# Second gate's logits of three batches made by GpSimd and VectorE instead of TensorE, with one context buffer

**Trace summary.** How to read it: one execution, slowest core, us unless ns; L and a number is a source line. 1 busy time by engine, 2 the same in 40 slices (tenths; PEclk the granted TensorE clock), 3 DMA queues, 4 the chain that set the end, 5 groups by cost and what they waited for, 6 DMA issues and landing times.

```text
span 2984.9 us, 75805 instructions
## 1 busy us (share of the span) xinstructions
PE 2836.4 (95%) x32180; PEld 1818.0 (61%) x32180; DVE 1670.7 (56%) x3922; ACT 1169.5 (39%) x2019; POOL 470.0 (16%) x331
## 2 busy tenths in 40 slices
PE   6999999999999499996999999999999999999978
PEld 5787878777777377774444454544545445454458
DVE  4676767676666222223566546665466654656532
ACT  3343434333433100003555535555355553555422
POOL 1333333334433301110000000000000000000012
PEclk9999999999999799998999999999999999999979
DMA  4333332323332322204000001000010000000214
GB/s 122 75 71 78 67 65 48 64 49 70 60 67 49 124 80 89 88 17 115 1 1 1 1 1 43 1 8 6 1 43 1 5 2 1 29 1 2 71 44 162
DMA packets 356991, 135.79 MB, mean 45 GB/s; under 512 B 286553, under 2 KB 344772, under 8 KB 356656
## 3 DMA queue, kind: packets, MB, share of 16 engines
q1 hardware_dynamic: 337776, 98.85, 14.8%
q10 hardware_dynamic: 13120, 20.97, 2.1%
q0 software_dynamic: 5760, 11.12, 1.1%
HBM read 79.58 MB, written 55.28 MB: 45 GB/s over the span
## 4 chain that ended last, share of the span: by engine, by line
PE 53%; DVE 1%; DMA 0%; ACT 0%; issue 0%; POOLq 0%; POOL 0%; DVEq 0%; ACTq 0%
PE at_ring L1894 17%; PE at_mix L1931 16%; PE at_ring L1850 9%; PE at_ring L1857 4%; PE at_ring L1863 4%; PE m_bank L1264 1%; PE m_bank L1276 1%; PE at_ring L1836 0%; PE at_ring L1829 0%; PE at_ring L1823 0%; DMA at_x_ln<-x 0%; PE m_bank L1250 0%; ACT m_hid L1189 0%; DVE at_row L1631 0%; DVE at_bn L1590 0%
## 5 line engine op out<-in xcount | busy, mean ns | idle before, releaser
L1514 ACT ACTIVATE at_E<-at_ring,at_ntop 128x1024 f32<-128x1024 f32 x512 | 571.0, 1115 | 722.4 <-DVE at_ntop L1613 722.3
L1613 DVE TENSOR_REDUCE at_ntop<-at_ring 128x1 f32<-128x1024 f32 x512 | 603.1, 1220 | 245.4 <-PE at_ring L1894 245.4
L1894 PE MATMUL at_ring<-m_rows,at_K 64*128 64x512 f32 x2048 | 510.3, 617 | 3.0 <-ACT at_E L1514 2.6
L1931 PE MATMUL at_mix<-at_E,at_Vs 128*64 128x512 f32 x2048 | 495.9, 605 | 0.0
L1894 PEld LDWEIGHTS at_ring<-m_rows,at_K 64*128 64x128 f32 x2048 | 176.7, 186 | 331.1 <-issue 167.4
L1850 PEld LDWEIGHTS at_ring<-m_w,m_w 128*128 128x128 f32 x1016 | 174.3, 191 | 203.7 <-issue 189.7
L1850 PE MATMUL at_ring<-m_w,m_w 128*128 128x256 f32 x1016 | 288.3, 407 | 0.6 <-ACT m_w L1496 0.6
L1931 PEld LDWEIGHTS at_mix<-at_E,at_Vs 128*64 128x64 f32 x2048 | 124.2, 136 | 181.2 <-issue 156.8
L1620 DVE RECIPROCAL at_rsum<-at_esum 128x2 f32<-128x2 f32 x256 | 42.2, 165 | 273.2 <-ACT at_E L1514 268.9
L486 ACT ACTIVATE dl_Y<-dl_low 128x1024 f32<-128x1024 f32 x32 | 32.8, 1025 | 348.9 <-PE dl_low L786 348.9
L1857 PEld LDWEIGHTS at_ring<-m_w,m_w 128*128 128x128 f32 x1016 | 148.8, 191 | 10.4
(11 more groups left out here) (222 smaller groups left out, 4052.8 us busy)
## 6 DMA issues: line engine op xcount, KB each, us to landing
dl_g_blocks<-dl_G SPq DMA_DIRECT2D x64, 256.0 KB, 4.0
m_w<-L_ffn_W ACTq DMA_DIRECT2D x10, 1024.0 KB, 6.4
m_w<-L_ffn_w ACTq DMA_DIRECT2D x10, 1024.0 KB, 6.4
dl_t_blocks<-dl_TB SPq DMA_DIRECT2D x32, 256.0 KB, 2.2
slots<-dl_empty SPq DMA_DIRECT2D x25, 260.0 KB, 2.9
m_w<-L_ffn_W SPq DMA_DIRECT2D x6, 1024.0 KB, 10.2
m_w<-L_ffn_w SPq DMA_DIRECT2D x6, 1024.0 KB, 9.4
m_rows<-slots SPq DMA_DIRECT2D x8, 650.0 KB, 4.2
```

Source lines behind the costliest of these rows:

```text
L1514: act.activation(E[:, i], ring[(2 * g + h) % 3][:].rearrange("p i s -> p (i s)"), ACT.Exp, bias=ntop[:, i:i + 1], accum_out=esum[:, i:i + ...
L1613: dve.tensor_reduce(ntop[:, i:i + 1], ring[(2 * g + h) % 3][:].rearrange("p i s -> p (i s)"), AX.X, ALU.max, negate=True).then_inc(ntop_ok, 1)
L1894: last = pe.matmul(ring[(2 * g + h) % 3][:, q], K[HEAD[h], n % 2, t * P:(t + 1) * P], Q[HEAD[h], n % 2, q * 512:(q + 1) * 512], start=True ...
L1931: last = pe.matmul(mix[HEAD[h], q], Vs[:, i], E[:, i, q * 512:(q + 1) * 512], start=(t == 0), stop=(t == TB - 1))
```

**Old kernel.**

| what | value |
|---|---|
| median of 3 runs | 2991.15 us (2988.02 to 2993.56) |
| the profiled execution: time, span | 2986.71 us, 2984.9 us |
| mean granted TensorE clock | 0.978 |
| busy: TensorE, VectorE, ScalarE, GpSimd | 95%, 56%, 39%, 16% of the span |
| attention loop, from the first context copy to the last | 1432.0 to 2858.3 us |
| idle time of TensorE before its score products in the loop | 3.0 us in all |
| the two scalings of the values in an undisturbed step | 0.42 us |

**Computes.**

```python
x = x + _L0_attn_ref(_layernorm(x, axis=-1), L0_attn_Wq, ...)     # delta rule, 16 heads
x = x + _L0_ffn_ref(_layernorm(x, axis=-1), L0_ffn_Wr, ...)       # 8 experts
x = x + _L1_attn_ref(_layernorm(x, axis=-1), L1_attn_q_w, ...)
x = x + _L1_ffn_ref(_layernorm(x, axis=-1), L1_ffn_gate_w, ...)

def _L1_attn_ref(x, q_w, q_b, k_w, k_b, v_w, v_b, l_w, l_b):
    q = jnp.einsum('bsd,hpd->bhsp', x, q_w) + q_b
    k = jnp.einsum('bsd,hpd->bhsp', x, k_w) + k_b
    v = jnp.einsum('bsd,hpd->bhsp', x, v_w) + v_b
    scores = jnp.einsum('bhqp,bhkp->bhqk', q, k) / jnp.sqrt(jnp.float32(P))
    attn = jax.nn.softmax(scores, axis=2)
    ctx = jnp.einsum('bhqk,bhkp->bqhp', attn, v)
    concat = ctx.reshape(ctx.shape[0], ctx.shape[1], H * P)
    return concat @ l_w.T + l_b

def _L1_ffn_ref(inputs, gate_w, gate_b, w1, b1, w2, b2):
    tokens = inputs.reshape(-1, D)
    logits = tokens @ gate_w + gate_b
    probs = jax.nn.softmax(logits, axis=-1)
    expert_idx = jnp.argmax(probs, axis=-1)
    ...
```

**Modification.** For the first three batches the logits of a tile are made as one elementwise product of the normalised tile with the gate (a copy of the 256 x 8 gate is held in every partition, 2,048 numbers) on GpSimd. Three halving sums on GpSimd take it down to 32 x 8, and one reduction on VectorE makes the last sum. There is one buffer for the partial sums. This is done over the steps of pairs 3 and 4 of the following batch, one tile in two steps. The transposes, the copies of them and the logit products of TensorE are left for the last batch only. The context of a batch has one buffer instead of two. The turning of the next batch's tokens, its normalising and the routing of the batch before come one pair later. The left-out hunks only renumber waits.

```diff
@@ -1290,11 +1290,13 @@
     CH = S // 4
-    TURN, STATS, NORM = 5, 3, 4
-    M_STATS, M_NORM, M_TURN, M_ROUTE = 1, 2, 3, 5
+    TURN, STATS, NORM = 6, 3, 5
+    M_STATS, M_NORM, M_GATE, M_ROUTE = 1, 2, 3, 6
+    PARTS = 32
     NX, M_COLS = 4, 512 - 2 * TB * E_N
@@ -1333,7 +1335,9 @@
         Vs = sb("Vs", [P, 4, DH])
-        CT = sb("CT", [P, 2, HP, S])
+        CT = sb("CT", [P, HP, S])
+        gate = sb("gate", [P, D, E_N])
+        parts = sb("parts", [P, D, E_N])
         wr = sb("wr", [P, KD, E_N])
@@ -1360,6 +1364,7 @@
             sem, ("m_stats", "m_moments", "m_std_ok", "m_rstd_ok", "xm_ok", "mt_ps", "mt_ok", "lg_ps", "lg_ok"))
+        gate_ok, folded, summed = map(sem, ("gate_ok", "folded", "summed"))
         chain, shift_ok, ex_ok, hot_ok, cn_ps, cn_ok, slot_ok = map(
@@ -1389,20 +1394,16 @@
-        def routing(g):
-
+        def counted(g):
             n, t = g // TB, g % TB
-            b, a = n // HP - 1, n % HP
-            if b < 0:
-                return None, None, None
-            turned = (b, t) if a == M_TURN else None
-            logits = None
-            if a == M_TURN and t > 0:
-                logits = (b, t - 1)
-            if a == M_TURN + 1 and t == 0:
-                logits = (b, TB - 1)
-            return turned, logits, b if a == M_ROUTE and t == 3 else None
+            return n // HP - 1 if n >= HP and n % HP == M_ROUTE and t == 3 else None
+
+        def gated(g):
+
+            n, t = g // TB, g % TB
+            i = (n % HP - M_GATE) * TB + t
+            return (n // HP - 1, i // 2) if n >= HP and 0 <= i < 2 * TB and i % 2 == 1 else None
@@ -1429,6 +1430,8 @@
             sp.dma_start(wr[:], Wr.rearrange("(k p) n -> p k n", p=P)).then_inc(gate_in, 16)
+            sp.dma_start(gate[:].rearrange("p d e -> p (d e)"),
+                         Wr.rearrange("d e -> (d e)").unsqueeze(0).broadcast_to([P, D * E_N])).then_inc(gate_in, 16)
             sp.dma_start(bias_r[:], br.unsqueeze(0).broadcast_to([P, E_N])).then_inc(gate_in, 16)
@@ -1474,6 +1477,27 @@
+            folds = [0]
+
+            def fold(ins):
+                folds[0] += 1
+                ins.then_inc(folded, 1)
+                pool.wait_ge(folded, folds[0])
+
+            def gate_tile(b, t):
+                at = TB * b + t
+                if at == 0:
+                    pool.wait_ge(gate_in, 64)
+                pool.wait_ge(xm_ok, at + 1)
+                since(pool, summed, at)
+                pool.tensor_tensor(parts[:], xn[:, t].unsqueeze(2).broadcast_to([P, D, E_N]), gate[:],
+                                   ALU.mult).then_inc(gate_ok, 1)
+                pool.wait_ge(gate_ok, at + 1)
+                n = D // 2
+                while n >= PARTS:
+                    fold(pool.tensor_tensor(parts[:, 0:n], parts[:, 0:n], parts[:, n:2 * n], ALU.add))
+                    n //= 2
+
@@ -1481,6 +1505,8 @@
                 if b > 0:
+                    for t in range(TB):
+                        gate_tile(b - 1, t)
                     send(b - 1)
@@ -1516,8 +1542,8 @@
                 act.wait_ge(c_ps, TB * (n + 1))
-                since(act, o_ps, TB * (n // HP - 1))
-                act.activation(CT[:, (n // HP) % 2, n % HP], mix[:].rearrange("p i s -> p (i s)"), ACT.Copy
+                since(act, o_ps, TB * (n // HP))
+                act.activation(CT[:, n % HP], mix[:].rearrange("p i s -> p (i s)"), ACT.Copy
                                ).then_inc(ct_ok, 1)
@@ -1527,10 +1553,9 @@
             def keep_m_turned(b, j, ps):
-                at = TB * b + j
-                act.wait_ge(mt_ps, at + 1)
-                since(act, lg_ps, at - NX + 1)
-                act.activation(m_xT[:, at % NX], ps.rearrange("p (k t) -> p k t", k=KD), ACT.Copy).then_inc(mt_ok, 1)
+                act.wait_ge(mt_ps, j + 1)
+                since(act, lg_ps, j - NX + 1)
+                act.activation(m_xT[:, j % NX], ps.rearrange("p (k t) -> p k t", k=KD), ACT.Copy).then_inc(mt_ok, 1)
@@ -1551,17 +1576,12 @@
                 turned, output = side(g)
-                m_turned, _, _ = routing(g)
                 if turned:
                     act.wait_ge(xT_ps, TB * turned[0] + t + 1)
-                if m_turned:
-                    act.wait_ge(mt_ps, TB * m_turned[0] + t + 1)
                 if n + 1 < NP:
...
                     keep_turned(*turned, spare(g)[:, 0, CH:CH + KD * P])
-                if m_turned:
-                    keep_m_turned(*m_turned, spare(g)[:, 0, CH:CH + KD * P])
                 if g + 1 < NG:
@@ -1598,7 +1618,7 @@
                 since(dve, xT_ps, TB * b)
-                since(dve, mt_ps, TB * (b - 1))
+                since(dve, gate_ok, TB * (b - 1))
                 dve.tensor_scalar(xn[:, j], x_ln[:, j], mv[:, j, 0:1], rstd[:, j:j + 1],
@@ -1649,9 +1669,20 @@
+            def sum_logits(b, t):
+                at = TB * b + t
+                folds = (D // PARTS).bit_length() - 1
+                dve.wait_ge(folded, folds * (at + 1))
+                dve.tensor_reduce(logit[:, t], parts[:, 0:PARTS].rearrange("p d e -> p e d"), AX.X, ALU.add
+                                  ).then_inc(summed, 1)
+
+            def add_bias(b):
+                dve.wait_ge(summed, TB * (b + 1))
+                step(dve.tensor_tensor(logit[:], logit[:], bias_r[:].unsqueeze(1).broadcast_to([P, TB, E_N]), ALU.add))
+
             def keep_logits(b, first, n, ps):
-                dve.wait_ge(lg_ps, TB * b + first + n)
-                dve.tensor_tensor(logit[:, first:first + n] if n == 1 else logit[:, 0:n],
+                dve.wait_ge(lg_ps, first + n)
+                dve.tensor_tensor(logit[:, 0:n],
                                   ps.rearrange("p (t e) -> p t e", e=E_N),
@@ -1742,19 +1773,17 @@
                 turned, output = side(g)
-                _, m_logits, m_count = routing(g)
+                m_count = counted(g)
                 if output:
                     dve.wait_ge(o_ps, output_tiles(g))
-                if m_logits:
-                    dve.wait_ge(lg_ps, TB * m_logits[0] + m_logits[1] + 1)
                 if m_count is not None:
...
                     add_residual(output[0], output[1], output_tiles(g), spare(g)[:, 1, P:P + D])
-                if m_logits:
-                    keep_logits(*m_logits, 1, spare(g)[:, 1, M_COLS:M_COLS + E_N])
+                if gated(g):
+                    sum_logits(*gated(g))
                 if m_count is not None:
@@ -1766,7 +1795,8 @@
                     if a == M_ROUTE and t == 0:
-                        shift(b - 1, TB * b)
+                        add_bias(b - 1)
+                        shift(b - 1, 0)
                     if a == M_ROUTE and t == 1:
@@ -1830,10 +1860,9 @@
             def m_logits(b, j, ps):
-                at = TB * b + j
-                pe.wait_ge(mt_ok, at + 1)
+                pe.wait_ge(mt_ok, j + 1)
                 for k in range(KD):
-                    last = pe.matmul(ps, m_xT[:, at % NX, k], wr[:, k], start=(k == 0), stop=(k == KD - 1))
+                    last = pe.matmul(ps, m_xT[:, j % NX, k], wr[:, k], start=(k == 0), stop=(k == KD - 1))
                 last.then_inc(lg_ps, 1)
@@ -1860,7 +1889,7 @@
                 for a in pairs:
-                    last = pe.matmul(ps, CT[:, b % 2, a, j * P:(j + 1) * P], wo[:, a],
+                    last = pe.matmul(ps, CT[:, a, j * P:(j + 1) * P], wo[:, a],
                                      start=(a == pairs[0]), stop=(a == pairs[-1]))
@@ -1877,13 +1906,8 @@
                         pe.wait_ge(y_ok, output_tiles(g - 2))
-                    m_turned, m_logit, m_count = routing(g - 2)
-                    if m_turned:
-                        pe.wait_ge(mt_ok, TB * m_turned[0] + m_turned[1] + 1)
-                    if m_logit:
-                        pe.wait_ge(lg_ok, TB * m_logit[0] + m_logit[1] + 1)
-                    if m_count is not None:
-                        pe.wait_ge(cn_ok, m_count + 1)
+                    if counted(g - 2) is not None:
+                        pe.wait_ge(cn_ok, counted(g - 2) + 1)
                 else:
@@ -1899,7 +1923,7 @@
                 turned, made = side(g)
-                m_turned, m_logit, m_count = routing(g)
+                m_count = counted(g)
                 if n + 1 == NP and not made:
@@ -1908,15 +1932,11 @@
                         turn(*turned, spare(g)[:, 0, CH:CH + KD * P])
-                    if m_turned:
-                        m_turn(*m_turned, spare(g)[:, 0, CH:CH + KD * P])
                     values(n + 1, t, spare(g)[:, 1, 0:P]).then_inc(v_ps, 1)
...
                     output(b, j, pairs, spare(g)[:, 1, P:P + D]).then_inc(o_ps, 1)
-                if m_logit:
-                    m_logits(*m_logit, spare(g)[:, 1, M_COLS:M_COLS + E_N])
                 if m_count is not None:
```

More of the change, by code:

```diff
@@ L1457, in _ @@
             sp.wait_ge(stored, 16 * B)
-            sp.wait_ge(gate_in, 48)
+            sp.wait_ge(gate_in, 64)
         @block.gpsimd
@@ L1669, in shift @@
```

(6 more changed lines are left out.)

**Predicted.** The prediction took attention to be bound by TensorE and summed 2991 - 21 (removed work) + 41 (late scaling) + 8 (sums between scalings) = 3019 us, slower by 0.9%, with a range of 2984 to 3072 us.

**Effect.** The edit cost 0.7% of the run time.

The changed kernel took 3011.84 us (median of 4 runs, 3009.42 to 3017.75), the kernel before beside it 2991.02 us: a ratio of 1.007, with a 95% interval of 1.0057 to 1.0082. It is slower by 20.8 us.

The account below looks back on a forecast made before the run.

Parts of the forecast that it names:

- TensorE bounds the loop: Attention loop: TensorE is the bound, as its score products wait only 3.0 us in all for others.
- The removed work is worth 21.4 us: TensorE: two transposes and two logit products fewer per tile for 24 tiles save 9.2 + 12.2 = 21.4 us.
- GpSimd keeps up: GpSimd: product, three sums and handshakes take about 9 us per tile, under the two steps of 5.3 us given.
- The product takes as long as the bias addition, 4.55 us: GpSimd: multiplying 2,048 elements per tile takes the bias addition's 4.55 us; the sums take 2.3, 1.1 and 0.6 us.
- The scaling is blocked until the product's end: VectorE's two scalings of the values, 0.42 us undisturbed, wait until GpSimd's running instruction ends, near 2560.0 instead of 2556.7.
- It is 3.3 us late and TensorE loses 1.7 us per tile, 41 us: Scaling 3.3 us late, less 0.7 us VectorE and 0.9 us ScalarE slack: TensorE loses 1.7 us per tile, 41 for 24.
- 8 us for sums that slip between the two scalings: A GpSimd sum slipping between a step's two scalings costs 2.3 us more there; 8 us added in all.
- One buffer and the later turning add no wait: One context buffer, and tokens turned one head pair later, add no wait that the prediction could see.

**Why the prediction was right, and which of its terms were off.**

The change takes 24 tiles of gate work from TensorE (two transposes and two logit products each) and gives it to GpSimd. The forecast was 3019 us, in a range of 2984 to 3072; the change measured 3011.84 us against 2991.02.

**The main cause.** VectorE's scaling of the values does not get done while GpSimd's product or one of its halving sums runs, and ends just behind it. The new 3.75 us product starts 0.9 us ahead of that scaling in each of 24 tiles, so the scaling ends 2.6 us late, TensorE has 1.2 us of slack against that, and it loses 1.44 us per tile, 34.6 us in all. The removed work gives back 13.6 us. The sum is +21.0 us in the attention loop, and +20.8 us was measured. With GpSimd's work cut to a 0.64 us product, and VectorE's sum, the single buffer and the new order kept, the kernel took 2980.6 us and the loop 13.6 us less than before. With the same product in four instructions it took 2978.0 us. With the product held until the scaling was done it took 2987.5 us. The kernel before, timed beside these three, took 2992.6 us.

The Trainium skill, page "SBUF — State Buffer", section "Who interferes with whom", says that VectorE's `tensor_scalar` can enter a mode in which it also uses the pair of memory ports that it shares with GpSimd, and that whichever engine issues first then holds this pair for its whole instruction while "the other fully blocks". The trace agrees with the blocking: two scalings took 3.05 us instead of 0.42 and ended 0.2 us behind the product's end. That the ports are what the scaling waits for is the page's account; no run here tests it. The page also says that VectorE's `tensor_reduce` never contends on this chip. The traces agree as far as they go: with the product held until the scaling was done, the two maxima of a step lay wholly inside it and took 2.35 us together, where one took 1.220 us on average before the change. The maxima read PSUM, however.

Point by point:

- *TensorE bounds the loop.* Right. The score products had waited 3.0 us in the whole loop, and a delay of the scaling beyond its slack of about 1.2 us came out in the time: 2.6 us late cost 1.44 us, 1.7 us late cost 0.46, and 0.8 us late cost nothing.
- *The removed work is worth 21.4 us.* Mis-sized: it is 13.6 us. The 21.4 was the sum of the busy times of the transposes and the logit products, but matmuls are pipelined, and their spans overlap those of their neighbours. The step with gate work took 5.86 us from scores to scores (1907.15 to 1913.01), the one without 5.29 (1857.62 to 1862.91). The difference, 0.57 us per tile, is the price, where the busy times add up to 0.89:

```profile
1907.15 1.99 PE L1894 MATMUL at_ring<-m_rows,at_K 64*128 64x512 f32 x8
1909.07 1.13 PE L1850 MATMUL at_ring<-m_w,m_w 128*128 128x256 f32 x4
1910.04 0.38 PE L1829 MATMUL at_ring<-m_cst,at_xn 128*128 128x128 f32 x2
1910.26 0.61 PE L1857 MATMUL at_ring<-m_w,m_w 128*128 128x128 f32 x4
1910.70 0.51 PE L1836 MATMUL at_ring<-at_wr,at_m_xT 128*128 128x8 f32 x4
1911.14 1.94 PE L1931 MATMUL at_mix<-at_E,at_Vs 128*64 128x512 f32 x8
1913.01 1.99 PE L1894 MATMUL at_ring<-m_rows,at_K 64*128 64x512 f32 x8
```

  This is the timeline of TensorE before the change: the 0.38 us transposes and the 0.51 us logit products begin 0.16 us and 0.17 us ahead of the end of what stands in front of them.
- *GpSimd keeps up.* Right: 3.75 + 2.36 + 1.27 + 0.72 = 8.1 us of work per tile, in two steps of 10.6 us. VectorE's last sum never waited.
- *The product takes as long as the bias addition, 4.55 us.* Mis-sized: 3.75 us with the same number of elements. The halving sums took 2.36, 1.27 and 0.72 us, where 2.3, 1.1 and 0.6 were estimated.
- *The scaling is blocked until the product's end.* Right, and the step that decided the sign. It had been read from one place of the trace before, where the first of two scalings that met GpSimd's bias addition ended near its end.
- *It is 3.3 us late and TensorE loses 1.7 us per tile, 41 us.* The lateness was 2.6 us, as the product is shorter by 0.8 us; it also starts 0.9 us ahead of the scaling and not 1.2. The slack was 1.2 us, not 0.7 + 0.9 = 1.6. Of those two, the 0.7 us ahead of the maxima is real. The 0.9 us is not: the score products also wait for ScalarE's copy of the next pair's projection, which runs behind the exponential. In the timeline of the kernel before it ended only 0.44 us ahead of the scores, which started at 2555.83:

```profile
2554.92 0.47 ACT L1505 ACTIVATE m_rows<-at_ring,at_b_q 128x256 f32<-128x256 f32 x1
```

  So the slack was 0.7 + 0.4 = 1.2 us (0.71 and 0.44 before rounding), and all 24 waits of 0.8 us at the scores are for such a copy. Both errors together took 41 us to 34.6.
- *8 us for sums that slip between the two scalings.* Not needed: the longest single scaling of the changed kernel took 2.895 us, just the rest of one product. The halving sum waits for the product's signal and starts 0.08 us behind its end, and by then the second scaling had begun; that this gap is what lets the second scaling through was not tested by itself. With the product in four instructions without such waits a piece did get in between, and the second scaling took 1.08 us.
- *One buffer and the later turning add no wait.* Right: pairs 5 and 6 together took 86.84 us against 86.80.

The errors go both ways (8 us too much gain, 6 and 8 us too much loss), so the forecast lies only 7 us above the measured time. That it comes so near is in part luck.

**What to carry to other kernels.**

Before work goes to an idle GpSimd, look in the trace for the VectorE instructions that stop beside it (here the scalings did, the maxima did not), and compare the length of its longest single instruction with their slack, not its busy share. Leave room for a second one: without a wait between them, a piece got in between two scalings. The same elements in shorter instructions turned a loss of 0.7% into a gain of 0.5% here, and one wait that starts the long instruction behind the critical VectorE one was enough for a gain of 0.14% (95% interval 0.04 to 0.23%). Price work that leaves TensorE by the spacing of starts with and without it (0.57 us), since its busy times (0.89 us) count the overlaps twice.

**What was not expected of the hardware.**

A GpSimd product of 2,048 elements took 3.75 us, while an addition of 2,048 elements took 4.53 us; the traces do not tell which of the operation, the in-place output or the layout of the operands makes the difference. Back-to-back GpSimd instructions can take turns with waiting VectorE ones: in the kernel with four pieces, at the first tile of a batch, the first scaling took 989 ns, behind one piece, and the second 1110 ns, behind the next. At a later tile the first scaling took its usual 253 ns and the second 1079. That first scaling had begun 0.17 us before the end of the piece that was running, so a meeting this short did not lengthen it.
